# A decoder layer in fp32: one group of rows kept whole, another activation for the first tile, and other orders on VectorE and ScalarE

## What was changed

- In batch 5, the second group of context rows (blocks 3 and 4) is no longer split: two whole fp32 products take the place of six split ones, they go first in `pv(5)`, and the split of that group falls away on ScalarE, GpSimd and VectorE.
- Tile 0 takes the Silu function: ScalarE writes the silu itself, and VectorE does one product for each of four chunks and no longer two. ScalarE is asked for Silu's table ahead of it and for Exp's behind it.
- Of w_gate's four sums of magnitudes ScalarE does two and VectorE two (before: three and one), in another order.
- VectorE's order changes: `add_scan` goes before `weight_scale(0)`; `normalise(NT)` goes behind; the row maxima of batch 1 go before `wx_lo` and after it, no longer behind the constants `sel`; `ln3_low` is a step of its own behind `p_lo`; and in `both(6, 4)` `p_lo` goes ahead of the mean.
- On TensorE, in `both(6, 4)`, `down_small` goes before the rest of `down`, and `sum_groups` before the scores.

```diff
-    ABS_AT = {0: [(0, 0)], 1: [(0, 1), (0, 3)], 2: [(1, 0), (1, 1)], 3: [(1, 2), (1, 3)]}
-    ABS_COUNT = [3, 7, 11]
+    ABS_AT = {1: [(0, 0), (0, 1)], 2: [(1, 0), (1, 1)], 3: [(1, 2), (1, 3)]}
+    ABS_COUNT = [2, 6, 10]
     ROUND_AT = {2: [(0, 0), (0, 1)], 3: [(0, 2), (0, 3)], 4: [(1, 0)], 5: [(1, 1)]}
...
         r_st.back()
         PT_whole = r_st.at("PT_whole", [P, TT, S], F32)
+        PT_group = r_m.at("PT_group", [P, TT - 4, S], F32)
         PT_lo = r_m.at("PT_lo", [P, TT, S], F32R)
...
         PT_PARTS = ((0, P, 3), (3, P, TT - 4), (TT - 1, TR, 1))
+        SILU = (0, NT - 2, NT - 1)
         BY_POOL = [(NT - 2, 0), (NT - 2, 1), (NT - 2, 2), (NT - 2, 3), (NT - 1, 0), (NT - 1, 1)]
-        LAST_PART = (SMALL + 2, 2)
+        BY_VECTOR = [(SMALL + 2, 2)]
+        WHOLE_PART = (SMALL + 2, 1)
+        def rows_split(b, n):
+            return 3 * (b - WHOLE_PV) + n + 1 - (1 if (b, n) > WHOLE_PART else 0)
+        def rows_done(b, n):
+            return rows_split(b, n) - (1 if b > SMALL + 2 else 0)
+        def p_split(b):
+            return 3 * (b - WHOLE_PV) + 3 - (1 if b >= WHOLE_PART[0] else 0)
         tern = [w_gate, w_up, w_down]
...
                 t.then_inc(p_turned, 1)
             def pv(b, parts=(0, 1, 2)):
+                order = (1, 0, 2) if b == WHOLE_PART[0] else (0, 1, 2)
                 if 0 in parts:
-                    pe.wait_ge(*((PT_hi_ready, 3 * b + 3) if b < WHOLE_PV else (PT_ready, 3 * (b - WHOLE_PV) + 3)))
+                    pe.wait_ge(*((PT_hi_ready, 3 * b + 3) if b < WHOLE_PV else (PT_ready, p_split(b))))
                     if b == 1:
...
                     elif b > 1:
                         pe.wait_ge(x2_ready, b - 1)
-                    if b < WHOLE_PV:
+                    if b < WHOLE_PV or b == WHOLE_PART[0]:
                         pe.wait_ge(ctx_in[b % 2], 32 * (b // 2 + 1))
-                for n in parts:
+                for n in order:
+                    if n not in parts:
+                        continue
                     r, j0, j1 = ROW_PARTS[n]
-                    if (b, n) == LAST_PART:
-                        pe.wait_ge(ctx_ready_v, 1)
-                    elif b >= WHOLE_PV:
-                        pe.wait_ge(ctx_ready, 3 * (b - WHOLE_PV) + n + (0 if b > LAST_PART[0] else 1))
+                    if (b, n) in BY_VECTOR:
+                        pe.wait_ge(ctx_ready_v, BY_VECTOR.index((b, n)) + 1)
+                    elif b >= WHOLE_PV and (b, n) != WHOLE_PART:
+                        pe.wait_ge(ctx_ready, rows_done(b, n))
                     for j in range(j0, j1):
+                        start, stop = n == order[0] and j == j0, n == order[2] and j == j1 - 1
                         if b < WHOLE_PV:
-                            mm = pe.matmul(psY[0:S, :], PT_whole[0:r, j, :], ctx_whole[b][0:r, j, :], start=(j == 0), stop=(j == TT - 1))
+                            mm = pe.matmul(psY[0:S, :], PT_whole[0:r, j, :], ctx_whole[b][0:r, j, :], start=start, stop=stop)
+                        elif (b, n) == WHOLE_PART:
+                            mm = pe.matmul(psY[0:S, :], PT_group[0:r, j - j0, :], ctx_raw[b % 2][0:r, j, :], start=start, stop=stop)
                         else:
                             mm = mm3(psY[0:S, :], PT_hi[0:r, j, :], PT_lo[0:r, j, :], ctx_hi[0:r, j, :], ctx_lo[b % 2][0:r, j, :],
-                                     j == 0, j == TT - 1)
+                                     start, stop)
                 if 2 in parts:
...
                     turn_hid(f - 1, 0, bank[3])
                 if f - 1 == SMALL:
+                    down_small(bank[4])
                     down(f - 2, bank[5], KI - 3, KI)
-                    down_small(bank[4])
+                    sum_groups(bank[3])
                 else:
...
                     scores(b + 1, 0)
                     turn_q3(f, True)
-                    sum_groups(bank[3])
                 else:
...
                 if not first:
                     act.wait_ge(pv_mm, b)
-                for j0, n, k in PT_PARTS:
+                for i, (j0, n, k) in enumerate(PT_PARTS):
                     c0 = (j0 % 3) * S
-                    act.activation((PT_whole if b < WHOLE_PV else PT_hi)[0:n, j0:j0 + k, :], p_bank(b, j0 // 3)[0:n, c0:c0 + k * S].rearrange("p (k s) -> p k s", k=k),
+                    act.activation((PT_whole if b < WHOLE_PV else PT_hi)[0:n, j0:j0 + k, :] if (b, i) != WHOLE_PART else PT_group[0:n, 0:k, :], p_bank(b, j0 // 3)[0:n, c0:c0 + k * S].rearrange("p (k s) -> p k s", k=k),
                                    ACT.Copy).then_inc(PT_hi_ready, 1)
...
                     act.wait_ge(pg_ready, NC * f + c - 1)
                 act.activation(tt[c % 2][:, :], gu_bank(f, c)[0], ACT.Tanh, scale=sg[par]).then_inc(t_ready, NC if f == SMALL else 1)
+            def table(function):
+                act.activation(spare[:, :], eps[:, :], function).then_inc(passed_a, 1)
             def silu_gate(f, c, par):
...
             p_hi(2)
             q_hi(4)
+            table(ACT.Silu)
             copy_x2(0)
             cols_hi(3, 1)
             scale_y(2)
-            tanh_gate(0, 0, 0, first=True)
+            silu_gate(0, 0, 0)
             y_hi(2)
-            for c in range(1, NC):
-                tanh_gate(0, c, 0, first=True)
+            silu_gate(0, 1, 0)
             cols_hi(4, 0)
+            silu_gate(0, 2, 0)
+            silu_gate(0, 3, 0)
+            table(ACT.Exp)
             softmax(3)
...
             normalise(SMALL + 1)
             for j in range(2 * KD - 1):
-                if j == KD + 1:
-                    dve.wait_ge(rstd_ready, 3)
-                    normalise(NT)
                 if j == 2 * KD - 2:
...
                 sru_scan(j)
                 if j == 0:
+                    weight_abs(0, 2)
                     rows_lo(SMALL)
...
                     rows_lo(SMALL + 1)
                     normalise(SMALL + 3)
-                    weight_abs(0, 2)
+                    weight_abs(0, 3)
                 if j == 1:
...
                     rows_lo(SMALL + 3)
                 if j == 2:
-                    weight_scale(0)
                     add_scan(0)
                 if 2 <= j < 2 * KD - 2:
                     add_scan(j - 1)
+                if j == 2:
+                    weight_scale(0)
                 if j == KD + 1:
+                    dve.wait_ge(rstd_ready, 3)
+                    normalise(NT)
                     normalise(NT + 1)
...
             def p_lo(b):
                 for n, (j0, r, k) in enumerate(PT_PARTS):
+                    if (b, n) == WHOLE_PART:
+                        continue
                     c0 = (j0 % 3) * S
...
             def ln3_stats(f, par):
                 ln3_sum(f, par)
-                ln3_mean(f, par)
+                ln3_bn(f)
+                ln3_mean(f)
+                ln3_low(f)
             def ln3_sum(f, par):
...
                 n, n0 = P, LN3 * f
-                dve.tensor_reduce(low[0:n, :], x2_bank(f)[0:n, :], AX.X, ALU.min).then_inc(ln3_step, 1)
                 dve.wait_ge(mv3_ready, f + 1)
...
                 n = ROWS[f]
                 hc = hid[0:n, c * 512:(c + 1) * 512]
-                dve.wait_ge(t_ready, NC * f + c + 1)
+                dve.wait_ge(t_ready, NC * (f - 1) + c + 1)
                 dve.scalar_tensor_tensor(hc, tt[c % 2][0:n, :], 1.0, gu_bank(f, c)[0][0:n, :], ALU.add, ALU.mult).then_inc(pg_ready, 1)
...
                 if maxima and c in (1, NC - 1):
                     hidden_max(f, (0, NC - 1)[c > 1])
+            def hidden_silu(f, c):
+                n = ROWS[f]
+                hc = hid[0:n, c * 512:(c + 1) * 512]
+                dve.wait_ge(pg_ready, NC * f + c + 1)
+                dve.wait_ge(up_mm, NC * f + c + 1)
+                dve.tensor_tensor(hc, hc, gu_bank(f, c)[1][0:n, :], ALU.mult).then_inc(hid_ready, 1)
+                hidden_max(f, c)
             def hidden_small(f):
                 n, hc = ROWS[f], hid[:, 0:512]
-                dve.wait_ge(t_ready, NC * f + NC)
+                dve.wait_ge(t_ready, NC * f)
                 dve.scalar_tensor_tensor(hc, tt[0][:, :], 1.0, gu_bank(f, 0)[0], ALU.add, ALU.mult).then_inc(pg_ready, NC)
...
             def both(b, f):
-                ln3_stats(f, f % 2)
-                p_lo(b)
+                ln3_sum(f, f % 2)
+                ln3_bn(f)
+                if f - 1 == SMALL:
+                    p_lo(b)
+                    ln3_low(f)
+                    ln3_mean(f)
+                else:
+                    ln3_mean(f)
+                    p_lo(b)
+                    ln3_low(f)
                 ln3_quant(f, f % 2)
...
             weight_round(2, 2)
             weight_round(2, 3)
+            softmax_max(1, 0)
             dve.wait_ge(wx_hi_ready, 1)
             dve.tensor_tensor(wx_lo[:, :, :], wx_raw[:, :, :], as_f32(wx_hi[:, :, :]), ALU.subtract).then_inc(wx_ready, 1)
+            softmax_max(1, 1)
             dve.wait_ge(wstep, 9)
...
```

(53 more changed lines are left out.)

## The computation

```python
x = x + scan_causal(sigmoid(g) * tanh(v), 0.001 + 0.998 * sigmoid(d))   # g, v, d = layernorm(x) @ W.T + b
q, k, v = layernorm(x) @ Wq.T, ctx @ Wk.T, ctx @ Wv.T                    # ctx: 8 x 722 x 512
x = x + softmax(where(mask == 0, -inf, q @ k.T / sqrt(512))) @ v
# bitlinear: activations rounded to 8 bits by the row's maximum, weights to -1, 0, 1 by their mean size
x = x + bitlinear(silu(bitlinear(layernorm(x), w_gate)) * bitlinear(layernorm(x), w_up), w_down)   # 512 -> 2048 -> 512
```

## Where the time went without the edit

| | |
|---|---|
| time, median of 3 runs | 286.74 us (285.97 to 286.8) |
| the profiled execution | 286.76 us, span 284.8 us |
| TensorE matmul busy | 271.3 us (95%) |
| VectorE, ScalarE, GpSimd busy | 206.7, 155.3, 107.9 us (73%, 55%, 38%) |
| granted TensorE clock | full speed in all 40 slices |
| chain that ended last | PE 56%, DVE 18%, DMA 7%, POOL 5%, SPq 4%, ACT 4%, issue 4% |
| a product of VectorE for the gate (line 1683) | 16 x 683 ns |
| a Tanh of ScalarE for the gate (line 1218) | 17 x 685 ns |
| a Silu of ScalarE (line 1228) | 688 ns |
| a table load of ScalarE (lines 1097 and 1369) | 2 x 1,283 ns |
| a sum of magnitudes on ScalarE (line 1125, w_gate) | 3 x 1,926 ns |
| busy TensorE, 145 to 165 us and 205 to 225 us | 18.59 and 17.93 of 20 us |

### Its profile

The page is one execution under the profiler, slowest core; times in us unless marked ns, Lnnn a source line. Parts: engine busy times, 40 slices in busy tenths (PEclk is TensorE's granted clock), DMA queues, the critical chain, the costliest instruction groups (busy, mean ns, idle before and its releaser), DMA issues.

```text
span 284.8 us, 4154 instructions
## 1 busy us (share of the span) xinstructions
PE 271.3 (95%) x1474; PEld 197.7 (69%) x1486; DVE 206.7 (73%) x475; ACT 155.3 (55%) x245; POOL 107.9 (38%) x76
## 2 busy tenths in 40 slices
PE   6999999999999999899998999999998899999996
PEld 6689998999997694447566558647766547655454
DVE  2768869998976795614699797788784798645673
ACT  1557299920685332338454844754765753744761
POOL 1106650003002000018724783495197491733610
PEclk9999999999999999999999999999999999999999
DMA  6999991059159981538553135451736310001002
GB/s 237 393 375 419 319 417 60 1 166 387 38 167 348 355 283 44 200 106 274 145 206 104 11 132 175 139 143 37 263 117 217 95 48 0 0 0 39 1 1 76
DMA packets 23411, 46.58 MB, mean 164 GB/s; under 512 B 1354, under 2 KB 9802, under 8 KB 22366
## 3 DMA queue, kind: packets, MB, share of 16 engines
q1 hardware_dynamic: 23390, 46.31, 47.7%
HBM read 44.66 MB, written 1.64 MB: 163 GB/s over the span
## 4 chain that ended last, share of the span: by engine, by line
PE 56%; DVE 18%; DMA 7%; POOL 5%; SPq 4%; ACT 4%; issue 4%; DVEq 0%
PE bank L890 12%; PE bank L634 8%; DMA raw<-in_w_gateT 7%; PE bank L636 7%; PE bank L635 7%; PE bank L833 4%; POOL ctx_lo L585 3%; PE bank L951 3%; PE psS L799 2%; PE psS L634 2%; PE psS L635 2%; PE psS L636 2%; DVE w_gate L1483 2%; DVE scanT L1442 1%; PE bank L939 1%
## 5 line engine op out<-in xcount | busy, mean ns | idle before, releaser
L576 POOL TENSOR_TENSOR ctxT_lo<-ctxT_raw,ctxT_hi 128x1448 fp32r<-128x1448 f32 (+1 forms) x10 | 33.1, 3316 | 46.0 <-ACT ctxT_hi L1163 46.0
L585 POOL TENSOR_TENSOR ctx_lo<-ctx_raw,ctx_hi 128x1536 fp32r<-128x1536 f32 (+2 forms) x17 | 41.8, 2484 | 12.0 <-ACT ctx_hi L1170 12.0
L890 PE MATMUL bank<-w_up,h3T 128*128 128x512 bf16 x86 | 22.6, 379 | 0.1
L634 PE MATMUL bank<-hT_hi,w_lo 128*128 128x384 f32 (+1 forms) x64 | 22.5, 352 | 0.0
L890 PE MATMUL bank<-w_gate,h3T 128*128 128x512 bf16 x84 | 22.1, 379 | 0.2
L636 PE MATMUL bank<-hT_hi,w_hi 128*128 128x384 f32 (+1 forms) x64 | 22.0, 343 | 0.0
L635 PE MATMUL bank<-hT_lo,w_hi 128*128 128x384 f32 (+1 forms) x64 | 21.9, 342 | 0.0
L561 POOL TENSOR_SCALAR veps<-mv 128x3 f32<-128x3 f32 (+1 forms) x4 | 2.1, 519 | 50.0 <-DVE mv L1393 50.0
L569 POOL TENSOR_TENSOR w_lo<-w_raw,w_hi 128x512 fp32r<-128x512 f32 x9 | 12.4, 1401 | 19.1 <-ACT w_hi L1103 19.1
L1218 ACT ACTIVATE tt<-bank,col 128x512 f32<-128x512 f32 x17 | 11.6, 685 | 12.8 <-PE bank L890 11.7
L951 PE MATMUL bank<-w_down,hidT 128*128 128x512 bf16 x74 | 17.4, 379 | 0.8 <-ACT hidT L1264 0.5
(11 more groups left out here) (239 smaller groups left out, 752.9 us busy)
## 6 DMA issues: line engine op xcount, KB each, us to landing
ctx_raw<-in_ctx_rows SPq DMA_DIRECT2D x7, 1280.0 KB
ctxT_raw<-in_ctx_cols SPq DMA_DIRECT2D x7, 724.0 KB, 4.7
ctxT_raw<-in_ctx_cols SPq DMA_DIRECT2D x7, 720.0 KB, 8.9
raw<-in_w_gateT SPq DMA_DIRECT2D x1, 4096.0 KB, 20.2
raw<-in_w_downT SPq DMA_DIRECT2D x1, 4096.0 KB, 14.8
w_down<-in_w_upT SPq DMA_DIRECT2D x2, 1024.0 KB, 20.4
raw_rest<-in_w_upT SPq DMA_DIRECT2D x2, 1024.0 KB, 24.5
x<-in_x SPq DMA_DIRECT2D x2, 768.0 KB, 8.1
```

What stands on the lines that cost most here:

```text
L576: pool.tensor_tensor(ctxT_lo[:, :, t0:t1], ctxT_raw[:, :, t0:t1], as_f32(ctxT_hi[:, :, t0:t1]), ALU.subtract).then_inc(ctxT_ready[hf], 1)
L585: pool.tensor_tensor(ctx_lo[par][0:r, j0:j1, :], ctx_raw[par][0:r, j0:j1, :], as_f32(ctx_hi[0:r, j0:j1, :]), ALU.subtract).then_inc(ctx_re ...
L634: pe.matmul(dst, w_lo, x_hi, start=start, stop=False)
L890: mm = pe.matmul(gu_bank(f, c)[i][0:n, :], h3T[f % 2][:, k, 0:n], w[:, k, c * 512:(c + 1) * 512], start=(k == 0), stop=(k == KD - 1))
```

## A guess before measuring

TensorE was taken to bound the kernel, busy 271.3 of 284.8 us. Terms 0.9 + 1.0 + 0.5 + 0.7 + 0.5 - 0.33 = 3.3 us, counted as 2.9, gave 283.8 us, between 282.4 and 286.0.

## Measured

Run time went down by 1.6%.

The changed kernel takes 281.88 us (median of 4 runs, 281.69 to 282.36), against 286.77 us before (285.97 to 286.8): a ratio of 0.9838, 95% interval 0.9817 to 0.986.

What follows compares the result with a forecast made beforehand.

Steps and rivals of the forecast that it cites:

- only TensorE's own work and its gaps count: Whole kernel: TensorE bounds it, busy 271.3 of 284.8 us; freed work of other engines pays where it ends a gap.
- The row group kept whole: Batch 5: two whole blocks cost TensorE about 0.33 us more, but its 0.9 us wait for GpSimd's ctxT_lo goes.
- The row maxima of batch 1 ahead of the weight's split: Row maxima of batch 1 no longer behind wx_lo and the constants: should close the scores' 1.0 us wait.
- The recurrent stage: add_scan ahead of the weight scale should close most of a 0.7 us wait of TensorE; counted as 0.5 us.
- Tile 0 with Silu: VectorE loses four 683 ns products, against two 1.28 us table loads on ScalarE; waits may shrink 0.5 us in all.
- The orders of batch 6: Scores of batch 7 behind p_lo, 1.1 us gap: p_lo comes earlier, sum_groups fills it; taken as 0.7 us.
- 0.4 us taken off for new waits: Whole kernel: some of the summed 3.3 us will come back as new waits, so 2.9 us was counted.
- The strongest way to the other side: Exp's table load just ahead of batch 3's softmax, sum_groups waits, gaps merely move: 287.8 us; chance of slower 0.07.

## Looking back

### Why the prediction was right in kind and too small in size

The change made the kernel 4.9 us faster (286.77 to 281.88 us) because it closed gaps in which TensorE, busy 95% of the span, waited for a VectorE, ScalarE or GpSimd that was busy with, or stood waiting for, something not yet needed: in the profiled executions TensorE's idle time fell from 13.5 to 9.3 us. Undone one at a time, the parts cost TensorE 1.56 us (row maxima of batch 1 behind a weight's split), 0.91 (tile 0 with Tanh), 0.83 (sums of magnitudes), 0.78 (two orders of VectorE in the recurrent stage), 0.64 (whole row group) and 0.17 us (orders of batch 6): 4.89 us together, where the two traces differ by 5.03 us at TensorE's last turn. That the sums come so close is partly luck: 0.38 us of the 1.56 us is a standstill of VectorE in that one trace, and some 0.5 us of the gain between the traces (0.27 us ahead of batch 2's y, 0.27 us at batch 6 beyond its orders) no run isolates. In these traces a gap closed in one stage was not paid for in another; no two parts were put back together.

- **That only TensorE's own work and its gaps count: right.** By the traces' records VectorE's busy time fell by 1.5 us and TensorE's by 0.8 us, while TensorE's idle time fell by 4.2 us.
- **The row group kept whole, 0.9 us of TensorE's wait for GpSimd against 0.33 us of dearer products, net 0.57 us: right.** With the group split again and all else as changed, TensorE lost 0.64 us and waited 0.89 us for ctxT_lo; the kernel took 282.44 us. The dearer products measured 0.27 us.
- **The row maxima of batch 1 ahead of the weight's split, 1.0 us: right, a little low.** Between the two traces TensorE gained 1.23 us there. With them alone put back TensorE lost 1.56 us, 0.38 us of it by VectorE's standstill, and the kernel took 283.52 us.
- **The recurrent stage, 0.5 us: this is the term that was most mis-sized; it brought 1.50 us.** The forecast had one cause, add_scan ahead of the weight scale, and took the listed wait for x, 0.7 us, as the most that could be had. Three causes were at work. The sums of magnitudes had no term at all: before, ScalarE waited 5.66 us for w_gate at a sum that stood ahead of the next column's Tanh, and all behind it came late; with the sums alone put back TensorE lost 0.83 us and the kernel took 282.86 us. The two orders on VectorE were worth 0.44 us (add_scan) and 0.34 us (the layer norm row behind the scan); with these alone put back the kernel took 282.63 us. The three make 1.61 us, against 1.50 us between the traces of before and after. The forecast counted one gap of the list and passed by the smaller ones of the same stage (VectorE's normalised rows and its scan), which had the same late chain behind them.
- **Tile 0 with Silu, 0.5 us: mis-sized, it brought about 1 us.** What counted was not the sum of small waits but that VectorE ran from 142.66 to 151.62 us with a single pause of 0.30 us, so that it set the start of batch 3's softmax. With Tanh alone put back TensorE lost 0.91 us in that stage, and the kernel took 283.36 us (282.31 us in the traced execution). The two table loads, counted against it, cost nothing where they stand: ScalarE still waited 1.78 us behind the first and 1.63 us behind the second. A further 0.27 us came ahead of it, between the turn of probabilities of batch 1 and that of batch 2's y, where VectorE splits batch 2's probabilities before the mean and TensorE's wait for them fell from 0.36 us to almost nothing; that had no term either, and no run isolates it.
- **The orders of batch 6, 0.7 us: wrong.** With the old orders alone put back the kernel took 281.93 us, no more than with the new ones, and TensorE lost 0.17 us. The wait for the split probabilities became a wait for the clipped activations (0.6 us): the moved sum of groups had been filling that one. And of the 1.1 us wait from which the 0.7 us was taken, 0.35 us came with a standstill of VectorE that the trace of before alone has: with the old orders put back the wait was 0.76 us.
- **0.4 us taken off for new waits: not borne out.** New waits came (0.6 us for the clipped activations, 0.3 us more for the hidden tile), but in the stages of batch 6 and of tile 0, whose gains above are net of them; what TensorE had gained by batch 6's turn of y, 5.11 us, was still 5.03 us at the end.
- **The strongest way to the other side, a table load just ahead of the softmax and gaps that merely move: it did not come.** The load fell into idle time of ScalarE; of the gaps only that of batch 6 moved. The 287.8 us put on it do not follow from its own terms: 286.74 + 0.33 + 1.28 us is 288.35 us.

So the gain as forecast, 2.9 us, fell short of the 5.03 us between the traces by 2.1 us: 1.0 from the recurrent stage, 0.8 from tile 0 and the split ahead of it, 0.2 from the row maxima, 0.4 from the deduction, less 0.3 for batch 6.

### What to carry to other kernels

Where one engine is busy 95% of the time and each engine runs its list in order, look at what stands at the head of the other engines' lists in front of each gap, above all a step that waits for a transfer or prepares something for much later; moving it behind can be worth the whole gap (1.23 us for the row maxima), unless something else ends at the same place next (0.17 us at batch 6), and gaps in different stages added up here. A list of waits shows what each gap is now, not what the stage could give: several small waits in one stage can hang on one late step, and a stretch in which a second engine never pauses counts as a whole. Ahead of moving TensorE's own work into a gap, see which gap it fills today.

### What the runs showed of the hardware

A load of an activation table took 1.28 us, and the activations on either side of it stood 1.31 us apart (144.41 + 0.69 = 145.10 us to 146.41 us): nothing more came with it. The Trainium skill, on its page "ScalarE: Activation LUTs", section "What ACT_TABLE_LOAD costs", gives about 1283 ns for the load, which agrees, and about 1380 ns of drain on top, which this trace does not show.

A whole fp32 product is not cheaper than its three split ones in this shape: in the trace of before six whole blocks took 5.31 us, 0.89 us each, and five split ones 3.60 us, 0.72 us each. It paid here only for what it took off GpSimd.

The same first steps of the program began up to 0.5 us apart in the traces of these kernels (`turn_rows(0)` at 13.04 to 13.58 us), though no part that was put back stands ahead of them. Effects of a few tenths of a microsecond are therefore read between two steps of one trace and not from the end of the program.
